# Last stage of a six-layer kernel: where the low parts of decoded weights are computed, and the order of work on VectorE and ScalarE

### What does this kernel compute?

```python
def _L1_ffn_ref(x, gate_up_packed, gate_up_scales, down_packed, down_scales):
    ...
    w_gu = _dequant_fp4(gate_up_packed, gate_up_scales, GROUP_SIZE)
    w_down = _dequant_fp4(down_packed, down_scales, GROUP_SIZE)
    gate_up = jnp.einsum('bsh,oh->bso', x, w_gu)
    gate, up = (gate_up[..., :I], gate_up[..., I:])
    h = jax.nn.silu(gate) * up
    y = jnp.einsum('bsi,hi->bsh', h, w_down)
    rms = jnp.sqrt(jnp.mean(y * y, axis=-1, keepdims=True) + EPS)
    return y / rms
```

### Which lines change?

All low parts of weights are now computed on VectorE, and GpSimd has no work in the stage; one semaphore counts them in place of two. On ScalarE silu and the rounding of the gated rows of slice m come ahead of the rounding of the weights of slice m+2. On VectorE `gate(m)` comes ahead of the decode of slice m+2, `lower(m)` ahead of the decode of down weights, and the low parts of the weights come last.

```diff
         @block.gpsimd
-        def _(pool):
-            for u in sorted(set(down_unit)):
-                weights.cut_low(pool, nc.gpsimd, u)
...
         @block.vector
...
             for m in range(2):
-                weights.cut_low(dve, nc.vector, pair_unit[m])
+                weights.cut_low(dve, pair_unit[m])
             weights.decode(dve, down_unit[0])
+            weights.cut_low(dve, down_unit[0])
             for m in range(FC):
+                gate(m)
                 if m + 2 < FC:
                     weights.decode(dve, pair_unit[m + 2])
-                gate(m)
-                if m + 2 < FC:
-                    weights.cut_low(dve, nc.vector, pair_unit[m + 2])
                 lower(m)
                 if m % 2 == 0 and m + 2 < FC:
                     weights.decode(dve, down_unit[m + 2])
+                if m + 2 < FC:
+                    weights.cut_low(dve, pair_unit[m + 2])
+                if m % 2 == 0 and m + 2 < FC:
+                    weights.cut_low(dve, down_unit[m + 2])
...
         @block.scalar
...
             for m in range(FC):
-                if m + 2 < FC:
-                    cut_high(pair_unit[m + 2])
                 act.wait_ge(gate_ready, m + 1)
                 if m >= 2:
                     act.wait_ge(h_done, m - 1)
                 nc.scalar.activation(SG[:, m % 2, :], ps[:, 2 * (m % 2), :], ACT.Silu).then_inc(gated, 1)
                 round_h(m)
+                if m + 2 < FC:
+                    cut_high(pair_unit[m + 2])
                 if m % 2 == 0 and m + 2 < FC:
                     cut_high(down_unit[m + 2])
```

More of the change, by code:

```diff
@@ L2664, in __init__ @@
         self.high_cut = k.sem("f_high_cut")
-        self.low_cut = [k.sem(f"f_low_cut{i}") for i in range(2)]
+        self.low_cut = k.sem("f_low_cut")
         self.order = []
@@ L2716, in set_shifts @@
         dve.wait_ge(self.shift_chain, 4)
[L2718 to L2723, removed]
     def decode(self, dve, u):
@@ L2748, in decode @@
         if u >= 2:
-            self.wait_low(dve, u - 2)
+            dve.wait_ge(self.low_cut, u - 1)
         nc.vector.scalar_tensor_tensor(self.RAW[:, u % 2, 0:n], mag.bitcast(mybir.dt.float16), 16384.0, scales,
@@ L2755, in cut_high, with cut_low @@
         self.k.nc.scalar.copy(self.parts_of(u)[0], self.RAW[:, u % 2, 0:self.width(u)]).then_inc(self.high_cut, 1)
-    def cut_low(self, eng, vector, u):
+    def cut_low(self, dve, u):
         high, low = self.parts_of(u)
-        eng.wait_ge(self.high_cut, u + 1)
-        vector.tensor_tensor(low, self.RAW[:, u % 2, 0:self.width(u)], high.bitcast(F32), ALU.subtract)\
-            .then_inc(self.low_cut[self.order[u][0] == "down"], 1)
+        dve.wait_ge(self.high_cut, u + 1)
+        self.k.nc.vector.tensor_tensor(low, self.RAW[:, u % 2, 0:self.width(u)], high.bitcast(F32), ALU.subtract)\
+            .then_inc(self.low_cut, 1)
 def fp4_stage(k, a, weights, out):
@@ L2802, in _ @@
             sp.wait_ge(stored, 16 * TILES)
-        @block.gpsimd
-        def _(pool):
-            for u in sorted(set(down_unit)):
-                weights.cut_low(pool, nc.gpsimd, u)
         @block.vector
@@ L2892, in gate_up @@
                         nc.tensor.matmul(out, high, UL[:, g, :], start=False, stop=False)
-                    weights.wait_low(pe, pair_unit[m])
+                    pe.wait_ge(weights.low_cut, pair_unit[m] + 1)
                     for g in range(DC):
@@ L2900, in down @@
                 pe.wait_ge(h_low, m + 1)
-                weights.wait_low(pe, down_unit[m])
+                pe.wait_ge(weights.low_cut, down_unit[m] + 1)
                 high, low = (part[:, m // 2 % 2, m % 2 * D:(m % 2 + 1) * D] for part in (weights.DH, weights.DL))
```

### Where does the old version spend its time?

The page is one execution under the profiler, slowest core; times in us unless marked ns, Lnnn a source line. Parts: engine busy times, 40 slices in busy tenths (PEclk is TensorE's granted clock), DMA queues, the critical chain, the costliest instruction groups (busy, mean ns, idle before and its releaser), DMA issues. The chain is left out here.

```text
span 1361.7 us, 24842 instructions
## 1 busy us (share of the span) xinstructions
PE 1169.6 (86%) x8382; PEld 701.6 (52%) x8382; DVE 908.3 (67%) x1348; ACT 603.3 (44%) x760; POOL 466.7 (34%) x253
## 2 busy tenths in 40 slices
PE   2879999899989999698787887699999698887897
PEld 1245555455545555345454333488888343654675
DVE  4967777677767771485776767566766419668884
ACT  1056767576665656154331153533665111532223
POOL 3367778687867769000900042000000300000110
PEclk9999999899989999698557988799999799997899
DMA  6766546354545211604120020355443306000000
GB/s 191 194 172 194 152 143 186 109 186 148 164 130 151 56 40 39 264 32 138 62 77 1 15 79 0 123 185 194 173 157 123 125 0 255 3 1 0 1 1 31
DMA packets 78018, 146.28 MB, mean 107 GB/s; under 512 B 10864, under 2 KB 48752, under 8 KB 72304
## 3 DMA queue, kind: packets, MB, share of 16 engines
q1 hardware_dynamic: 75568, 143.80, 32.6%
q10 hardware_dynamic: 2368, 1.31, 0.4%
HBM read 115.19 MB, written 1.05 MB: 85 GB/s over the span
## 5 line engine op out<-in xcount | busy, mean ns | idle before, releaser
L577 DVE TENSOR_REDUCE MX<-ps 128x512 f32 x448 | 293.2, 689 | 109.2 <-PE ps L732 88.1
L500 POOL TENSOR_TENSOR PS<-PR 128x1024 f32<-128x1024 f32 x128 | 302.4, 2377 | 120.2 <-ACT PR L639 99.2
L639 ACT ACTIVATE PR<-ps 128x1024 f32<-128x1024 f32 x256 | 251.8, 1024 | 136.9 <-PE ps L757 113.4
L732 PE MATMUL ps<-KST,QST 96*128 96x512 bf16 (+1 forms) x448 | 161.9, 392 | 22.1 <-issue 8.6
L757 PE MATMUL ps<-QST,KST 128*128 (+1 forms) x1024 | 161.3, 277 | 3.6 <-ACT PR L639 3.0
L770 PE MATMUL ps<-PR,V 128*32 128x256 f32 x2048 | 136.8, 385 | 0.0
L757 PEld LDWEIGHTS ps<-QST,KST 128*128 (+1 forms) x1024 | 99.5, 99 | 51.4 <-issue 9.0
L1933 ACT CAST HIGH<-RAW 128x2048 fp32r<-128x2048 f32 x31 | 59.3, 1912 | 86.5 <-PE ps L1879 51.0
L1998 DVE TENSOR_TENSOR LOW<-RAW,HIGH 128x2048 fp32r<-128x2048 f32 x31 | 71.1, 2292 | 27.4 <-ACT HIGH L1933 27.4
L732 PEld LDWEIGHTS ps<-KST,QST 96*128 (+1 forms) x448 | 44.1, 99 | 84.9 <-issue 50.0
L770 PEld LDWEIGHTS ps<-PR,V 128*32 128x32 f32 x2048 | 54.3, 109 | 64.0 <-issue 37.8
(11 more groups left out here) (378 smaller groups left out, 2142.2 us busy)
## 6 DMA issues: line engine op xcount, KB each, us to landing
KF<-in_ctx_t SPq DMA_DIRECT2D x32, 512.0 KB, 3.9
V<-in_ctx_v SPq DMA_DIRECT2D x64, 256.0 KB, 3.0
RAW<-in_mem_t SPq DMA_DIRECT2D x16, 1024.0 KB, 4.8
RAW<-in_mem SPq DMA_DIRECT2D x16, 1024.0 KB, 4.8
KST<-KHI SPq DMA_DIRECT2D x252, 64.0 KB, 2.1
ABS<-in_ternary SPq DMA_DIRECT2D x24, 512.0 KB, 4.7
KST<-KMID SPq DMA_DIRECT2D x128, 64.0 KB, 2.1
XN<-in_ternary SPq DMA_DIRECT2D x12, 512.0 KB, 3.5
```

The costliest lines, as they stand in the source:

```text
L500: nc.gpsimd.tensor_tensor(PS[:, i, :], PR[:, 2 * (i % 2), :], PR[:, 2 * (i % 2) + 1, :], ALU.add)\
L577: nc.vector.reduce_max(MX[:, j, q, bass.ds(2 * it + blk, 1)], ps[:, ROW_BANK[n], :], AX_X).then_inc(row_maxed, 1)
L639: nc.scalar.activation(PR[:, i % 4, :].rearrange("p (a n) -> p a n", a=2), ps[:, 2 * (i % 2):2 * (i % 2) + 2, :], ACT.Exp).then_inc(probs_ ...
L732: mm = nc.tensor.matmul(ps[:, bank, :], QST[0:SPLIT, bass.ds(g, 1), j, q * P:(q + 1) * P].rearrange("p g t -> p (g t)"), kst[0:SPLIT, j, b ...
```

### How fast was the old version?

| what | before |
|---|---|
| device time, median of 3 (lowest, highest) | 1360.43 us (1358.56, 1360.99) |
| the profiled execution: its own time, its span | 1363.54 us, 1361.7 us |
| last stage: first matmul starts, last one ends | 1247.3 us, 1353.3 us |
| last stage: first matmuls (14) at some 0.43 us each | 1247.3 to 1253.7 us |
| TensorE, VectorE busy, 1289 to 1308 us | 19.00 us, 15.25 us |
| TensorE, VectorE busy, 1270 to 1289 us | 15.75 us, 15.25 us |
| granted TensorE clock, 1270 to 1289 and 1289 to 1308 us | 0.82, 1.00 |
| matmuls in the last stage | 396 |

### What was expected?

The prediction took a VectorE and ScalarE chain, with TensorE waiting, to bound the last stage. Removing 10.9 us of waits and low clock gave 1360.4 - 10.9 = 1349.5 us, range 1347.3 to 1353.0.

### Faster or slower?

The edit saved 0.98% of the run time.

| | before | after |
|---|---|---|
| device time, median (lowest, highest), 4 runs each | 1359.49 us (1357.98, 1360.99) | 1345.95 us (1344.07, 1348.46) |
| ratio, 95% interval | | 0.9902 (0.9880 to 0.9923) |
| the profiled execution: its own time, its span | 1363.54 us, 1361.7 us | 1345.03 us, 1343.3 us |
| last stage, first matmul to the end of the last | 107.98 us (1247.31 to 1355.29) | 94.87 us (1242.04 to 1336.91) |
| end of the last matmul to the end of the span | 6.4 us | 6.4 us |

What follows compares the result with a forecast made beforehand.

Steps and rivals of the forecast that it cites:

- What bounds the stage: Last stage: a chain through VectorE and ScalarE bounds it and TensorE waits, 7.6 us for the gated rows' low parts.
- GpSimd's subtraction stretches a scaling: Last stage, VectorE: beside GpSimd's 2.63 us subtraction one scaling takes 3.30 us instead of 1.22 us; moving it returns about 2.1 us.
- strongest rival: VectorE's scaling stays at 3.30 us, decodes delay low parts, some 60 matmuls run at low clock: 1363 us; slower had chance 0.02.
- TensorE without a gap: Last stage after the change: TensorE, needing 16.8 us per two slices for 72 matmuls, should run without waiting.
- VectorE's work for two slices: Last stage: products and low parts of rows 2.6 us, decodes 8.5 us, weights' low parts 3.7 us, together 14.8 us.
- the new order's spare time for the weights' low parts: Last stage: the weights' low parts, now last on VectorE, still come some 4 us before TensorE asks for them.
- The sum: Last stage: 106.0 us against 92.3 us of matmuls, 13.7 us more; 2.8 us stays, 10.9 us of waits and low clock goes.
- slow start: Start of the last stage: 14 matmuls at 0.43 us, whose 2.8 us of extra time stays after the change.
- the tail behind the last matmul: End of the kernel, after TensorE's last matmul: claimed to stay; the prediction gave it no size.

### Why was the prediction right in its mechanism and wrong in its size?

The prediction gave 1349.5 us (1347.3 to 1353.0), faster with a chance of 0.96. The kernel takes 1345.95 us: faster, but 1.35 us below the range.

**Main cause of the gain.** In the old order the low part of the gated rows, for which TensorE's down projection waits, stood behind one or two decodes of weights that are needed only two slices later. VectorE and ScalarE so took 18.8 us for two slices, and TensorE 16.8 us. With the new order alone, and GpSimd still at its old work, the kernel took 1347.25 us against 1360.3 us, and the stage 95.25 us against 107.98 us; the full change reaches 94.87 us. With the low parts of down weights moved to VectorE and the old order kept, no instruction was stretched any more, but a round still took 17.87 us and the kernel 1354.55 us. So the order is the main cause, and on top of it the move of low parts to VectorE adds some 0.4 us in the profiles, which the times do not resolve (ratios of 0.9895 without it and 0.9902 with it, to the kernel before).

**What bounds the stage: right.** The prediction named the chain of decode, rounding, silu, product and two low parts. Silu and the rounding of the gated rows put ahead by themselves, with VectorE's order kept, changed little (1358.5 us against 1360.3 us; a round still took 18.75 us), because the wait moved from silu to the rounding of weights. The chain goes through both engines, and both orders have to change; VectorE's new order beside ScalarE's old one would by the program wait for itself.

**GpSimd's subtraction stretches a scaling: right, and it counts less than the order.** The prediction expected some 2.1 us back for each down unit, against 1.22 us for the added subtraction. With the subtraction on VectorE and the old order the scalings fell from 2.17 to 1.22 us on average, a round from 18.8 to 17.87 us, about as that sum has it, and the kernel took 1354.55 us against 1360.3 us: 5.8 us less, not 13. Some 2 us of the waits left in that kernel come from where it puts the first unit's low part. The two parts do not add up, as either shortens the same chain, and once the chain is below TensorE's 16.8 us nothing more is to be had. The prediction's strongest rival, scalings that stay at 3.30 us, did not come about. Its 1363 us is not fully worked out: 60 matmuls at 0.2 us are 12 us, which with 1349.5 us make 1361.5 us, and the waits have no price of their own.

**TensorE without a gap: right.** After, it waits for nothing once the stage has begun, and the waits (8.2 us) went together with the low clock behind them (4.7 us). VectorE's work for two slices, put at 14.8 us, took 14.6 us (1260.07 to 1275.21 us, less 0.57 us of waiting). The prediction put the new order's spare time for the weights' low parts at some 4 us; it was 1.8 us for slice 2 (subtraction done at 1258.94 us, the first matmul that reads it at 1260.77 us) and 3.4 us for slice 4. That was too high, without effect.

**The sum: the step that failed.** The prediction said that "the stage took 106.0 us, 13.7 us more" than its matmuls, and so, less 2.8 us for a slow start that stays, that 10.9 us of waits and low clock would go. The stage took 108.0 us, and the waits inside it with the low clock behind them cost 12.9 us, counted from the matmuls' starts. The end of the stage was taken at 1353.3 us, where the chain of waits passes from TensorE to the square of the first output tile; the last matmul ends at 1355.29 us. The other terms held: the stage after was put at 92.3 + 2.8 = 95.1 us and takes 94.87 us, the slow start kept its 2.9 us, and the tail behind the last matmul is 6.4 us in both profiles. With 108.0 us the same sum gives 12.9 us and 1347.5 us. The remaining 1.5 us have no cause that a run shows; they are within what runs differ by: the runs after spread over 4.4 us, and the median before moved from 1360.43 to 1359.49 us with one more run.

### What carries over to other kernels?

Where engines run in program order, put the work that another engine waits for next ahead of the work that prepares later rounds, on every engine that the chain passes through; moving it on one engine alone can just shift the wait, as ScalarE's order by itself did here (1358.5 us against 1360.3 us). Compare the chain's time for a round with the busy time of the engine that should be the limit: once it was below here (TensorE's 16.8 us), relieving VectorE of GpSimd's contention brought nothing that the times resolve. And read a stage's length from the first and last instruction of the limiting engine in the timeline, since the chain of waits can leave that engine while it still works, here 2.0 us before its last matmul ended.

### What did the runs show of the hardware?

Some VectorE instructions beside GpSimd's subtraction ended soon after GpSimd did, by less than their own usual time, which fits waiting for GpSimd rather than running slowly beside it. In the kernel before, a scaling that usually takes 1.22 us started at 1304.99 us, and ended at 1308.29 us (3.30 us), 1.08 us after GpSimd's end at 1307.21 us; in the first round of the stage it was 1.09 us. With the new order and GpSimd still at work, a shift of 0.48 us took 1.64 us and ended 0.28 us after GpSimd's end. The product, which reads one operand from PSUM, took its usual 0.69 us there while GpSimd's subtraction ran. The Trainium skill, "SBUF — State Buffer", section "Who interferes with whom", says that a VectorE instruction with two SBUF inputs contends with a GpSimd instruction that reads SBUF, that one with at most one SBUF input outside the two-port modes does not, and that the shared ports are an exclusive lock. The trace agrees, with 3.30 us against 1.22 us for the scaling, whose two inputs lie in SBUF, and 0.69 us for the product, which has one of its two in PSUM; which mode the shift ran in, no run here shows.

The length of a single wait did not settle whether TensorE's clock fell after it. After idle times of 3.25 and 1.84 us in the kernel before, and of 3.21 and 1.76 us in the one with ScalarE's order alone, some 7 to 14 matmuls ran 0.43 us apart, the 1.2 GHz level (granted clock 0.50 from 1274.8 to 1280.9 us in the kernel before). After one of 2.00 us, in the kernel that only moved the low parts of down weights to VectorE, the matmuls stayed 0.23 us apart behind the first, the 2.4 GHz level (granted clock 1.00 from 1259.4 to 1265.0 us).
